# Attention rows scheduled further ahead, and loads reordered at the stage changes

**Profiler page.** How to read it: one execution, slowest core, us unless ns; L and a number is a source line. 1 busy time by engine, 2 the same in 40 slices (tenths; PEclk the granted TensorE clock), 3 DMA queues, 4 the chain that set the end, 5 groups by cost and what they waited for, 6 DMA issues and landing times.

```text
span 3899.3 us, 57577 instructions; the slowest of 8 cores (3889.6 to 3899.3 us)
## 1 busy us (share of the span) xinstructions
PE 3466.0 (89%) x18080; PEld 1639.1 (42%) x18080; DVE 1963.9 (50%) x3382; ACT 1391.9 (36%) x2088; POOL 282.5 (7%) x516
## 2 busy tenths in 40 slices
PE   5999999999999999999958778887887787878799
PEld 3444444444444444444424344444444443444344
DVE  5577655555555555555524444434343444444243
ACT  5312333333333333333224343443434343434332
POOL 1000000000000000000000000000000000000011
PEclk9889999999999999999979999999999999999999
DMA  7334333333333333333552323232652323232797
GB/s 245 113 119 130 111 110 110 109 110 110 109 109 109 111 112 111 111 111 112 163 203 93 108 92 117 97 110 98 203 175 101 105 95 111 90 103 93 240 309 247
DMA packets 132869, 508.29 MB, mean 130 GB/s; under 512 B 19584, under 2 KB 19600, under 8 KB 122336
## 3 DMA queue, kind: packets, MB, share of 16 engines
q1 hardware_dynamic: 102528, 415.28, 34.0%
q0 software_dynamic: 30048, 89.33, 6.5%
HBM read 416.46 MB, written 88.08 MB: 129 GB/s over the span
## 4 chain that ended last, share of the span: by engine, by line
PE 77%; ACT 9%; issue 6%; DVE 5%; DMA 2%; DVEq 1%; ACTq 0%; SPq 0%; POOL 0%; POOLq 0%
PE psum L904 46%; PE psum L976 12%; ACT E_r L800 8%; PE psum L996 6%; PE psum L938 5%; PE psum L925 3%; PE psum L949 3%; DVE dg L677 2%; DVE mx L669 1%; PE psum L863 1%; DVE rl L674 1%; DMA sti<-dw 1%; DMA stf<-wv 1%; DMA YT<-y_scr 1%; ACT ET L809 0%
## 5 line engine op out<-in xcount | busy, mean ns | idle before, releaser
L904 PE MATMUL psum<-T,wS 128*128 128x512 f16 x3552 | 800.3, 382 | 0.0
L809 ACT CAST ET<-psum 128x512 f16<-128x512 f32 (+3 forms) x640 | 334.2, 522 | 918.5 <-PE psum L938 918.3
L976 PE MATMUL psum<-hE,Wd 128*128 128x512 bf16 x2048 | 571.5, 382 | 20.5 <-ACT dst L785 20.2
L976 PE MATMUL psum<-hO,Wd 128*128 128x512 bf16 x2048 | 569.7, 381 | 20.3 <-DMA hO<-h_scr 20.3
L669 DVE TENSOR_REDUCE mx<-psum 128x1 f32<-128x128 f32 (+15 forms) x256 | 330.6, 1291 | 439.1 <-PE psum L927 439.1
L904 PE MATMUL psum<-B,wA 128*128 128x512 f16 x2368 | 542.1, 382 | 0.0
L904 PEld LDWEIGHTS psum<-T,wS 128*128 128x128 f16 x3552 | 349.8, 98 | 426.4 <-issue 31.2
L938 PE MATMUL psum<-dg,E_r 128*128 128x128 f16 x2176 | 225.2, 218 | 322.2 <-DVE dg L677 317.7
L938 PEld LDWEIGHTS psum<-dg,E_r 128*128 128x128 f16 x2176 | 146.3, 97 | 571.5 <-issue 526.3
L904 PEld LDWEIGHTS psum<-B,wA 128*128 128x128 f16 x2368 | 233.3, 99 | 284.5 <-issue 22.1
L773 ACT ACTIVATE sil<-C_r,gs_c 128x512 bf16<-128x512 f32 x256 | 184.6, 722 | 438.1 <-DVE C_r L628 172.9
(11 more groups left out here) (87 smaller groups left out, 3134.7 us busy)
## 6 DMA issues: line engine op xcount, KB each, us to landing
sti<-dw SPq DMA_DIRECT2D x256, 512.0 KB, 3.2
sti<-gw SPq DMA_DIRECT2D x128, 512.0 KB, 5.2
sti<-uw SPq DMA_DIRECT2D x128, 512.0 KB, 4.6
h_scr<-h_r POOLq DMA_DIRECT2D x256, 128.0 KB, 2.0
stf<-wqk SPq DMA_DIRECT2D x40, 512.0 KB, 4.6
x_r<-x SPq DMA_DIRECT2D x16, 1024.0 KB, 8.0
hE<-h_scr SPq DMA_DIRECT2D x16, 1024.0 KB, 11.3
hO<-h_scr SPq DMA_DIRECT2D x16, 1024.0 KB, 17.0
```

The lines of the kernel that those rows point to most:

```text
L809: e.copy(ET[r.unit % 2][:].rearrange("p (b h q) -> p b h q", b=16, h=2) [:, 4 * c:4 * c + nbk, r.h, :], bank(4, 0, 128 * nbk).rearrange("p ...
L904: mm = e.matmul(bank(pbank(n, pi, g)), w[LEFT[pi]][:, k * 128:(k + 1) * 128], RIGHT[pi][:, g * 4096 + k * 512:g * 4096 + k * 512 + 512], s ...
L976: mm = e.matmul(bank(6 + b), Wd[p % 4][:, (k % 8) * 128:(k % 8) * 128 + 128], hb[b][:, k * 512:(k + 1) * 512], start=(k == 0), stop=(k == 63))
```

**Starting point.**

| what | value |
|---|---|
| time before, median of 3 (lowest to highest) | 3913.41 us (3913.34 to 3915.81) |
| profiled execution: its time, span of the slowest core | 3900.83 us, 3899.3 us |
| TensorE busy | 3466.0 us, 89% of the span |
| VectorE, ScalarE busy | 1963.9 us (50%), 1391.9 us (36%) |
| chain that ended last | PE 77%, ACT 9%, issue 6%, DVE 5%, DMA 2% |

**Reference program.**

```python
xn = _layernorm(x, axis=-1)                    # x: (8, 2048, 2048)
# attention on xn: Q, K, V = xn @ Wq.T, xn @ Wk.T, xn @ Wv.T; 16 query heads, 4 key heads of 128
Q = apply_rope(Q, 0); K = apply_rope(K, 0)
scores = jnp.einsum('bkgtd,bksd->bkgts', Qg, K) * scale       # scale = 1/sqrt(128)
scores = jnp.where(causal, scores, jnp.finfo(scores.dtype).min)
attn = jax.nn.softmax(scores, axis=-1)
s = (attn @ V, heads joined) @ Wp.T
# feed forward on xn, int32 weights minus 128, times a scale per row; inner size 8192
h = jax.nn.silu(xn @ Wg.T) * (xn @ Wu.T)
g = _silu(h @ Wd.T)
return x + s * g
```

**Modification.** The first two rows get scores at once. Afterwards the scores of row k are made behind the first turn of row k-1, and of row k-2 where the rows concerned are at most 8 blocks wide. Scores signal each chunk; the maximum is taken by chunks and then over the chunks, already negated. The factor of the scores goes into the weights of Q, and leaves the exponential. The exponential of row n+1 is placed behind the last but one copy of row n (the first, where scores are two rows ahead). Turns move to other ticks. In the input stage ten tiles of x are asked for before any weights of Q and K; the weights of V come on GpSimd's queue, and the V products run five tiles behind the transposes. At the change to attention, K is asked for earlier and the pieces of h in another order, with four down weights in between. For the last stage YT comes as 512 columns of each of the 16 heads, and then as three loads of 512 columns of all heads, without waits of their own but in queue order.

```diff
@@ -67,9 +67,17 @@
 T_ALL = _c
 
 
+def scores_after(k):
+
+    if k < 2:
+        return -1
+    return k - 2 if max(ROWS[k].nb, ROWS[k - 1].nb, ROWS[k - 2].nb) <= 8 else k - 1
+
+
 def attention_schedule():
     span = (0, 5, 7, 9, 11)
-    base, acc = [], 4.0
+    turn_at = ((), (0,), (0, 3), (0, 2, 5), (0, 2, 4, 7))
+    base, acc = [], 6.0
     for r in ROWS:
         base.append(int(acc))
         acc += 0.985 * span[r.nc]
@@ -79,28 +87,28 @@
     def put(table, tick, item):
         table.setdefault(tick, []).append(item)
 
-    put(pe, 0, ("S", 0, 0))
-    put(dve, 0, ("MX", 0, 0))
+    for k in range(2):
+        put(pe, 0, ("S", k, 0))
+        put(dve, 0, ("MX", k, 0))
     put(act, 0, ("EX", 0, 0))
-    put(dve, 3, ("DG", 0, 0))
     for r in ROWS:
         n, b = r.n, base[r.n]
-        put(pe, b, ("T", n, 0))
-        put(act, b, ("ET", n, 0))
-        if n + 1 < 256:
-            put(pe, b + 1, ("S", n + 1, 0))
-            put(dve, b + 1, ("MX", n + 1, 0))
+        put(dve, b - 1, ("DG", n, 0))
+        for c in range(r.nc):
+            put(pe, b + turn_at[r.nc][c], ("T", n, c))
+            if c == 0:
+                for k in (n + 1, n + 2):
+                    if 2 <= k < 256 and scores_after(k) == n:
+                        put(pe, b, ("S", k, 0))
+                        put(dve, b, ("MX", k, 0))
+            put(act, b + turn_at[r.nc][c], ("ET", n, c))
+            if n + 1 < 256:
+                early = scores_after(n + 1) < n
+                if c == (0 if early else max(0, r.nc - 2)):
+                    put(act, b + turn_at[r.nc][c], ("EX", n + 1, 0))
         if r.h == 0 and n > 0:
-            put(pe, b + 2, ("PV", r.unit - 1, 0))
-            put(dve, b + 3, ("Y", r.unit - 1, 0))
-        last = b + 1
-        for c in range(1, r.nc):
-            put(pe, b + 2 * c + 1, ("T", n, c))
-            put(act, b + 2 * c + 1, ("ET", n, c))
-            last = b + 2 * c + 1
-        if n + 1 < 256:
-            put(act, last, ("EX", n + 1, 0))
-            put(dve, base[n + 1] - 1, ("DG", n + 1, 0))
+            put(pe, b + 2 + r.nc // 3, ("PV", r.unit - 1, 0))
+            put(dve, b + 3 + r.nc // 3, ("Y", r.unit - 1, 0))
     put(pe, end + 2, ("PV", 127, 0))
     put(dve, end + 3, ("Y", 127, 0))
     return pe, dve, act
...
@@ -307,25 +315,27 @@
             ge(e, ln_xn, tt - 3)
             e.dma_start(x_r[tt % 4][:], x_d[tt * 128:(tt + 1) * 128, :]).then_inc(x_in[tt % 4], 16)
 
-        for tt in range(4):
+        for tt in range(10):
             load_x(tt)
-        for q in range(4):
+        for q in range(VP, VP + 4):
             load_piece(q)
-        for q in range(4, VP):
-            load_piece(q)
-        for tt in range(4, NT):
+        for tt in range(10, NT):
             load_x(tt)
-        for q in range(VP, DP0):
+        for q in range(VP + 4, VP + 4 * (NQK + 3)):
             load_piece(q)
 
         def load_k(kv):
             if kv >= 2:
-                e.wait_ge(pe_s, 64 * (kv - 1))
+                e.wait_ge(pe_s, T_FIRST[64 * (kv - 1)])
             else:
                 e.wait_ge(o_st, 64 * NQK)
...
@@ -340,7 +350,7 @@
 
         def load_q(head):
             if head >= 4:
-                e.wait_ge(pe_s, LAST_S[head - 4] + 1)
+                e.wait_ge(pe_s, T_FIRST[LAST_S[head - 4] + 1])
             else:
                 e.wait_ge(o_st, 64 * NQK)
                 if head == 0:
@@ -368,24 +378,28 @@
 
         for q in range(DP0, DP0 + 4):
             load_piece(q)
-        load_k(0)
-        load_h(0, 0, 0)
-        load_h(0, 0, 1)
         load_q(0)
-        load_h(0, 0, 2)
+        for pc in range(6):
+            load_h(0, 0, pc)
         load_v(0)
-        for pc in range(3, 8):
-            load_h(0, 0, pc)
         load_h(0, 1, 0)
         load_h(0, 1, 1)
         load_q(1)
+        load_h(0, 1, 2)
+        load_h(0, 1, 3)
+        load_h(0, 1, 4)
+        load_h(0, 1, 5)
+        for q in range(DP0 + 4, DP0 + 8):
+            load_piece(q)
+        load_h(0, 0, 6)
+        load_h(0, 1, 6)
+        load_h(0, 0, 7)
+        load_h(0, 1, 7)
         load_q(2)
-        for pc in range(2, 8):
-            load_h(0, 1, pc)
         load_q(3)
         load_k(1)
         load_v(1)
-        for p in range(4, DPN):
+        for p in range(8, DPN):
             load_piece(DP0 + p)
             if 128 <= p < 136:
                 load_h(1, 0, p - 128)
...
@@ -400,11 +414,15 @@
         for q in range(PP0, PP0 + 4):
             load_piece(q)
 
-        def load_yt(hd):
+        def load_yt0(hd):
             e.wait_ge(pe_dn, 248 + hd // 2 + 1)
             for i in range(2):
                 e.wait_ge(y_st[i], 32 * 2 * (hd // 2 + 1))
-            e.dma_start(YT[:, hd * T:(hd + 1) * T], y_scr[hd]).then_inc(yt_in[hd], 16)
+            e.dma_start(YT[:, hd * T:hd * T + 512], y_scr[hd][:, 0:512]).then_inc(yt_in[hd], 16)
+
+        def load_yt(ch):
+            e.dma_start(YT[:].rearrange("p (h t) -> p h t", h=16)[:, :, ch * 512:(ch + 1) * 512],
+                        y_scr[:, :, ch * 512:(ch + 1) * 512].rearrange("h p t -> p h t")).then_inc(ytc_in[ch], 16)
 
         def load_d(oc):
             if oc < 2:
@@ -423,11 +441,14 @@
             e.dma_start(xT[oc % 2][:], xt_d[oc * 128:(oc + 1) * 128, :]).then_inc(xT_in[oc % 2], 16)
 
         for hd in range(16):
-            load_yt(hd)
+            load_yt0(hd)
+        load_d(0)
+        load_yt(1)
         load_xt(0)
-        load_d(0)
+        load_yt(2)
+        load_yt(3)
+        load_d(1)
         load_xt(1)
-        load_d(1)
         for q in range(4, PPN):
             load_piece(PP0 + q)
...
@@ -435,7 +456,12 @@
                 load_xt((q - 1) // 2)
 
     def gpsimd_program(e):
-        e.dma_start(idh[:], idh_d).then_inc(const_in, 16)
+        e.dma_start(idh[:], idh_d).then_inc(idh_in, 16)
+        e.wait_ge(x_in[2], 16)
+        for q in range(VP):
...
@@ -522,18 +548,22 @@
                           [:, :, (tt % 4) * 128:(tt % 4) * 128 + 128],
                           src.rearrange("p (k t) -> p k t", k=8)).then_inc(tp_d, 1)
 
-        def t_sums(g):
+        def t_sum_op(g, i):
             s = slice(g * 4096, (g + 1) * 4096)
-            e.wait_ge(tp_a, 8 * g + 8)
-            e.wait_ge(tp_d, 8 * g + 8)
-            if g == 1:
-                e.wait_ge(ln_xn, NT)
-            e.tensor_tensor(T1[:, s], B12[:, s], B11[:, s], OP.subtract).then_inc(t_sum, 1)
-            e.wait_ge(t_sum, 4 * g + 1)
-            e.tensor_tensor(T2[:, s], B22[:, s], T1[:, s], OP.subtract).then_inc(t_sum, 1)
-            e.tensor_tensor(T3[:, s], B22[:, s], B12[:, s], OP.subtract).then_inc(t_sum, 1)
-            e.wait_ge(t_sum, 4 * g + 2)
-            e.tensor_tensor(T4[:, s], B21[:, s], T2[:, s], OP.subtract).then_inc(t_sum, 1)
+            if i == 0:
+                e.wait_ge(tp_a, 8 * g + 8)
+                e.wait_ge(tp_d, 8 * g + 8)
+                if g == 1:
+                    e.wait_ge(ln_xn, NT)
+                e.tensor_tensor(T1[:, s], B12[:, s], B11[:, s], OP.subtract).then_inc(t_sum, 1)
+            elif i == 1:
+                e.wait_ge(t_sum, 4 * g + 1)
+                e.tensor_tensor(T2[:, s], B22[:, s], T1[:, s], OP.subtract).then_inc(t_sum, 1)
+            elif i == 2:
+                e.tensor_tensor(T3[:, s], B22[:, s], B12[:, s], OP.subtract).then_inc(t_sum, 1)
+            else:
+                e.wait_ge(t_sum, 4 * g + 2)
+                e.tensor_tensor(T4[:, s], B21[:, s], T2[:, s], OP.subtract).then_inc(t_sum, 1)
 
         def sums_a(n):
             if n >= NG:
...
@@ -657,6 +690,7 @@
                     e.wait_ge(ropes, b + 5)
                     e.tensor_tensor(O2[:, s], rm[0][:], rm[1][:], OP.add).then_inc(ropes, 1)
 
+        wide = 0
         for t in range(NTICK + 8):
             if t % 8 == 2 and t // 8 + 3 >= 4:
                 down_cast(t // 8 + 3)
@@ -664,11 +698,20 @@
                 if kind == "MX":
                     r = ROWS[k]
                     w0 = r.bank * 512
-                    e.wait_ge(pe_s, k + 1)
                     ge(e, ex_a, k - 1)
-                    e.tensor_reduce(mx[k % 2][:], psum[:, w0:w0 + 128 * r.nb], AX, OP.max).then_inc(mx_d, 1)
-                    e.wait_ge(mx_d, k + 1)
-                    e.tensor_scalar(nm[k % 2][:], mx[k % 2][:], -SC, None, OP.mult).then_inc(nm_d, 1)
+                    if r.nc == 1:
+                        e.wait_ge(pe_s, T_FIRST[k] + 1)
+                        e.tensor_reduce(nm[k % 2][:], psum[:, w0:w0 + 128 * r.nb], AX, OP.max,
+                                        negate=True).then_inc(nm_d, 1)
+                        continue
+                    for c in range(r.nc):
+                        hi = min(128 * r.nb, 512 * c + 512)
+                        e.wait_ge(pe_s, T_FIRST[k] + c + 1)
+                        mm = e.tensor_reduce(mxp[k % 2][:, c:c + 1], psum[:, w0 + 512 * c:w0 + hi], AX, OP.max)
+                    mm.then_inc(mx_d, 1)
+                    wide += 1
```

(73 more changed lines are left out.)

**Outcome.** New time over old: 0.9304, so faster.

The changed kernel takes 0.9304 of the time of the kernel before (95% interval 0.9243 to 0.9366), which is 3641 us against 3913.4. Four times stand behind it: 3631.70, 3634.76, 3635.68 and 3665.43 us. In the last, which is the profiled one, cores 4 to 7 show a granted clock of 0.966 to 0.971 and are up to 1% longer than cores 0 to 3 at 0.98, so every row of the changed kernel here is of core 0, the core that the rows of before come from: its span is 3624.2 us against 3899.3.

The account below looks back on a forecast made before the run. The prediction took TensorE, waiting for others in attention and down projection, mainly for each row's scaled diagonal, as the bound. Minus 237, minus 18, minus 12 and plus 7 made minus 260, to 3653 us, range 3600 to 3725.

Parts of the forecast that it names:

- The waits for the diagonal: Attention and down projection: four fifths of 296 us of TensorE's waits for each row's scaled diagonal would go, minus 237 us.
- its main term: Attention rows: putting the next row's exponential in front of the row's last copy on ScalarE was worth about 1.3 us.
- The reservation: Attention rows: the last copy now waits for the exponential, so only four fifths of the 296 us were counted.
- The stage change: Change to attention: 20.3 us lost to the first odd h piece; bytes stay, only their order changes, minus 18 us.
- The input stage: Input stage: of 44.8 us of waits for normalised rows, 15.6 are first load; 12 of the other 29 would go.
- The projection: Last stage: only a quarter of YT is fetched early, the rest queues behind the last store, plus 7 us.
- The slower outcome: Attention stage: denser TensorE drops to clock 0.81, stage grows 20 us, whole about 3940 us; chance of slower 0.03.

**Why the prediction was right, and where its terms missed.**

**The main cause.** The kernel takes 0.9304 of its time because TensorE waits far less for the diagonal that scales each attention row: 317.7 us of such waits before, 78.2 after, in a stage that shrank from 1712.6 to 1418.8 us. The place of the exponential in ScalarE's program order does most of it. The changed kernel with only this put back, so that the exponential of the next row stands behind the last copy of the row again, took 0.979 of the time of the kernel before, and in rows of two to four chunks of 512 columns TensorE waited as long as before the change (244.6 us against 247.0). The early exponential alone, on the kernel before, gave 0.9725. Everything else in the change without it gave 0.979, so of 7.0 points 2.75 and 2.1 come with one of the two and another 2.1 only with both together: a maximum and copies that arrive early are worth nothing behind a late exponential, and an early exponential waits for a late maximum. Of the rest, making scores two rows ahead in narrow rows was worth about 40 us and the maximum in parts 14 us in the attention stage. How much is due to the scores and turns that stand at other ticks of the tables was not measured by itself.

**The waits for the diagonal: minus 237 us predicted, minus 224 measured.** The prediction took four fifths of 296 us, which are the waits without the longest one, at the stage change. Without that one they fell from 296.0 to 72.1 us, 76% of them. It read its main term off one row of 13 blocks, with the exponential of the next behind it: 1.3 us between the negated maximum and the exponential, all put down to the last copy. That reading was too large. In that row ScalarE was still at the third copy from 3374.43 to 3375.02 us, and in the same row after the change the exponential started 1.24 us sooner, 0.81 of it by the exchange with the last copy and 0.43 because the third copy came sooner. The exponential moved alone, on the kernel before, took 113 us of waits off 192 rows, 0.6 us each. The fall of 224 us came only with scores, maximum and turns that are earlier too, so the total is near for a reason that was only in part the stated one. The reservation, that the last copy would now wait for the exponential, was met: it runs right behind it, and the next turn there still waits 0.35 us for its diagonal.

**The stage shrank by more than its waits: this term was too small.** With the attention part of the change alone and the order of all loads as before, the attention stage took 1435.8 us, which is 276.9 less than 1712.6 at the same clock of 0.98; the prediction had 237 for it. TensorE's idle time holds only part of what it loses. A matmul of 512 columns is shown 0.382 us long while the next can start after 0.216, so up to about 0.17 us of each hold, an interruption of the stream of matmuls, lies inside the busy time. The place to see it is the idle time before the weight loads of the turns (us in total, times, longest), before and in the changed kernel with YT loaded in whole heads, whose trace is complete:

```profile
PEld psum L938 <- issue: 526.3, 443, 22.1
```

```profile
PEld psum L978 <- issue: 174.5, 218, 7.9
```

The Trainium skill, page "Perfetto Trace Analysis", section "Identifying the Most-Contended Engine", says that matmul busy time is a poor measure of closeness to the peak, since matmuls are pipelined. The trace agrees: 225 holds fewer, at 0.17 us each, make 38 us. TensorE's busy time in the stage fell from 1345.4 to 1303.6 us with the same matmuls, by 41.8. The other runs follow: with the exponential behind the last copy 296 holds and 1318.3 us busy, with the early exponential alone 435 holds and 1345.2 us, with the attention part alone 216 holds and 1300.4 us.

**The stage change: minus 18 predicted, minus 15.5 measured.** The attention stage took 1435.8 us with the old order of loads and 1420.3 with the new one, on two chips where the kernel before takes the same 3875 us. With the attention part alone the wait of 20.3 us for the first odd piece of h, an input of the down products, was already gone, but one of 23.3 us for Q of the second head stood in its place, because the second row's scores come at once. The new order cut that one to 15.1 us. It cut the wait for the third row's diagonal from 20.5 us to 6.4: the reciprocal for that diagonal stands behind a cast of down weights in VectorE's order, and the cast waits for their load. The longest wait for a diagonal is now elsewhere, at the return of the h loads: 9.2 us at 2689 us, where VectorE waits 8.97 us for down weights. The kernel before had no wait for a diagonal over 2.4 us but the one at the stage change.

**The input stage: minus 12 predicted, nothing measured.** The prediction let 12 of 29 us of waits for normalised rows fall. They did not: 44.8 us before, 45.4 after, spread over 10 waits instead of 5. Ten tiles of x were asked for first, and the second and third row were normalised 11 and 13 us sooner. But ScalarE also casts the weights of V between the rows, in its program order. The change starts these casts two rows later, and the weights now landed later too. So the longest wait after the first moved two rows down and kept its length, 12.0 us for 12.4. ScalarE before, and then after:

```profile
24.46 1.04 ACT L703 CAST Wv<-stf 128x1024 f16<-128x1024 f32 x1 [9.00 <-DMA stf<-wv]
```

```profile
26.59 1.04 ACT L746 CAST Wv<-stf 128x1024 f16<-128x1024 f32 x1 [2.87 <-DMA stf<-wv]
32.29 1.04 ACT L746 CAST Wv<-stf 128x1024 f16<-128x1024 f32 x1 [4.65 <-DMA stf<-wv]
```

The x of the row behind the last of these casts had landed at 18.1 us. DMA had been busy 0.86 of the first 60 us and was now busy 0.90 of it. The step that failed was to count such waits as slack that another order could free: with x first the weights of V came later, and the first cast of them still stood ahead of a row. Whether casts placed further back would free it was not tried. The first scores came 2.2 us earlier than before on core 0 and 5 to 6 us earlier on cores 1 to 3, at a higher clock of 0.99 against 0.98; on two other chips they came at 1912.9 and 1913.2 us with the old input stage and at 1913.0 to 1917.6 with the new one.

**The projection: plus 7 predicted, plus 20.9 measured, while on another chip the pieces alone cost 8 to 13.** The direction held: three quarters of YT, the attention output that this stage multiplies, 6 of 8 MB, now load behind the last store, in a stage that needs its DMA. The timeline of TensorE after the change:

```profile
3356.93 3.40 PE L1046 MATMUL psum<-YT,Wp 128*128 128x512 f16 x15 [1.82 <-ACT Wp L868]
3362.11 0.38 PE L1046 MATMUL psum<-YT,Wp 128*128 128x512 f16 x1 [1.78 <-DMA YT<-y_scr]
3373.17 5.70 PE L1046 MATMUL psum<-YT,Wp 128*128 128x512 f16 x16 [10.68 <-DMA YT<-y_scr]
3382.85 3.61 PE L1046 MATMUL psum<-YT,Wp 128*128 128x512 f16 x16 [3.98 <-DMA YT<-y_scr]
3391.48 3.79 PE L1046 MATMUL psum<-YT,Wp 128*128 128x512 f16 x10 [5.02 <-DMA YT<-y_scr]
```

A column piece is used up in 3.6 to 5.7 us and the next takes longer to come: 10.68 us of waiting, then 3.98, then 5.02. Waits for YT rose by 8.0 us, from 13.5 to 21.5, close to the 7 predicted. The other 13 us are clock, which the prediction had no term for: the same 1024 matmuls were busy 225.8 us before and 238.9 after, and the granted clock of the stage was 0.96 before and 0.91 after. The stage in two parts, after (length, busy us and instructions of TensorE, its weight loads, VectorE, ScalarE and GpSimd, then clock, DMA share, GB/s):

```profile
3356.90:3390.00 33.10, 13.08 (x48) 5.05 (x48) 4.15 (x6) 6.79 (x8) 1.66 (x4) 0.79 1.00 300
3390.00:3624.20 234.20, 225.79 (x976) 98.93 (x976) 84.36 (x122) 68.71 (x88) 33.09 (x61) 0.92 0.83 266
```

and the second part before, at 1.00:

```profile
3690.00:3899.30 209.30, 202.19 (x937) 91.51 (x935) 82.74 (x120) 67.86 (x87) 32.55 (x60) 1.00 0.89 282
```

On another chip the stage took 245.0 us in the mean of eight cores with YT in whole heads and 252.5 to 257.7 us in three kernels with column pieces, at 0.96 against 0.94 to 0.96. So the pieces cost 8 to 13 us there. Whether they also bring the lower clock is not shown, and why it fell to 0.91 stays open.

**The slower outcome,** that a denser TensorE would run the attention stage at 0.81, did not come: from 2400 to 3000 us it was busy 546.58 us of 600 at 0.99.

The sum, minus 260 us, came within 12 us of minus 272 (0.0696 of 3913.4). Part of that is luck: the attention term, some 40 us short, stood against input and projection terms that were about 10 and 14 us too favourable.

**What to carry to other kernels.**

Where engines take their items in program order, find the operation with the longest chain behind it and ask what stands in front of it that nobody waits for: here one copy ahead of each exponential cost 4.9% of the whole kernel once scores and maximum came early, and the kernel before had every engine under 90% busy. Judge such a move together with what feeds it, as either alone brought 2 to 3 points and both 7. Read its size from all that the engine still has to do at that moment, and not from the gap alone. Where the DMA engines are as good as full, here 0.86 to 0.90 busy over the first 60 us, a new order of loads moved a wait and didn't remove it. Look for the in-order engine that stands at a late load while the data of its next item is there.

**What the runs showed of the hardware.**

- Idle time of TensorE understates its holds. Over seven kernels with the same matmuls in the attention stage its busy time went from 1345 us at 443 holds of a turn's weight load down to 1300 at 216, near 0.2 us for each; 0.17 of that is the tail, the 0.382 us that a matmul is shown to last less the 0.216 to its successor.
- A higher clock early on won little. Core 0 before had a clock of 0.87 from 60 to 100 us and 0.81 from 100 to 150; after, it stayed at 1.00 up to 150 us. From 124 to 150 us TensorE did 122 matmuls instead of 101, and from 150 to 400 us, at 0.91 against 0.92, 1060 instead of 1075. The first scores came 2.2 us earlier. From 400 to 1900 us TensorE was busy 1500 of 1500 us on all eight cores, before and after, and the granted clock was 1.00.
- The granted clock differs by chip: 0.98 over the span on one chip and 0.99 on two others, for the same kernel, and with it 3913 and 3875 us. With the same input stage the first scores came at 1940.3 us at a clock of 0.983 on the one, and at 1912.9 us at 0.997 on another.
